# A hybrid block of state-space scan, attention and experts on one core: GpSimd's arithmetic moved to transfers and VectorE, a third state buffer, and the two state products reordered

## The chip, the cores and the metric

The kernel runs on one core of a Trainium2 chip. The metric is the device time in microseconds (us) of one execution, the median of several runs. Smaller is better.

The core has TensorE (matrix products, called PE in the profile; PEld is its weight load), VectorE (DVE), ScalarE (ACT), GpSimd (POOL) and SyncE (SP). Each runs its own list of instructions strictly in order, and waits on semaphores that the others raise. SP and GpSimd also issue DMA transfers.

## The reference, cut to what matters

Four layers over x of 8 batches, 1024 positions, 128 channels, each on a normalised x and added back to it: a selective state-space layer, a mixture of 8 experts, an attention of a closed form, and the same experts again.

```python
def _L0_attn_a_ref(x, ...):          # D_INNER 256, D_STATE 16
    xn = layernorm(x) * ln_g + ln_b
    xi, z = split(einsum('bsd,ed->bse', xn, in_w))
    xs = silu(causal_conv4(xi) + conv_b)
    xp = einsum('bsd,ed->bse', xs, xproj_w)
    delta = softplus(xp[..., :1] * dt_w[:, 0] + dt_b)
    Bm, Cm = xp[..., 1:17], xp[..., 17:]
    # for each of 16 states n, along the positions t:
    #   h[t] = exp(delta[t] * A[n]) * h[t-1] + delta[t] * Bm[t, n] * xs[t]
    #   y[t] += h[t] * Cm[t, n]
    y = (y + xs * D) * silu(z)
    return einsum('bse,de->bsd', y, out_w) + residual

x = x + _L0_attn_a_ref(_layernorm(x), ...)
x = x + _L0_ffn_ref(_layernorm(x), router_w, w1, w2)      # top 2 of 8 experts, gelu
x = x + _L0_attn_b_ref(_layernorm(x), Wqkv, temp, Wout, bout)
x = x + _L0_ffn_ref(_layernorm(x), router_w, w1, w2)
```

## The kernel before, in words

**Pipeline over batches.** The program has a prologue and then 11 steps i = 0 to 10. In step i the state-space scan of batch i runs, with the first experts (FFN1) of batch i-1, the attention of batch i-2, the second experts (FFN2) of batch i-3, and the preparation ("prep": layernorm, projections, convolution, delta) of batch i+1. Steps 0 to 7 have a scan; 8 to 10 are a tail of experts and attention. Experts of FFN2 start in step 3, those of FFN1 in step 1. In the code `has(i, lag)` says whether batch i-lag exists, and h, m, p stand for the lags 1, 2 and -1.

**Slots.** A step has eight slots, B0 to B3 (FFN2 groups) and A0 to A3 (FFN1 groups). A slot carries two of the 16 states, n0 and n1, and one group of two experts. On TensorE a slot is eight units, 0 to 7: each unit issues one `spread` and then a pair of `expert_in` products (units 0 to 3) or one `expert_out` (units 4 to 7), and then what `chains` adds at that unit (convolution, transposes, projections, `prep_z` for the gate z).

**A state on VectorE** is three parts, each on 128 partitions x 2 x 1024: `times_b` (du x B into the state buffer hs, in two halves of 512 positions), `scan` (the recurrence, in place, two instructions), and `times_c` (hs x C, in place, two halves). B and C come as rows that TensorE spreads over all partitions into three PSUM banks, bc_bank: a `spread` fills one bank for one half product, so that there are four uses of a bank in each state and eight in a slot. `spread` of a use waits until the use three before it has freed its bank (`bc_free`); with AHEAD = 1 a unit issues the spread of the next use. So in unit k TensorE waits for VectorE's use k-2, and stands still with all that is behind it.

**Sum over states.** GpSimd issues an accumulating transfer of 1 MB (`sum_states`: ypost += hs) after each `times_c`; hs has two buffers, so `times_b` of state j waits until the sum of state j-2 has landed (`hc_added`). GpSimd also issues the accumulating transfers of the experts' outputs (`add_expert`), and computes: `gate_y` (ypost x silu(z), two halves, at the start of B0), `add_bias` (A0), and two-part sums for delta (`soft_large` in A1, `soft_small` in A2). Its instructions too are in order.

**ScalarE** computes gelu and weighting for the experts, exp for the decays dA (three buffers), and in slot A2 the four `z_silu` of batch i+1, between two loads of activation tables (`silu_set`, `exp_ln_set`). In B0, right after the gelus, it computes the reciprocal root of the layernorm of batch i+1 (`prep_rsqrt`), for which VectorE's `prep_norm` waits late in B0.

## Time and profile before

| | |
|---|---|
| runs | 2056.22, 2061.23, 2060.27 us; median 2060.27 us |
| profiled execution | 2062.03 us, of which the span from first to last instruction is 2060.3 us |
| busy in the span | PE 1689.5 us (82%), DVE 1606.8 us (78%), ACT 1297.3 us (63%), POOL 511.6 us (25%) |
| mean granted TensorE clock | 0.889 of full speed |
| steps 0 to 7, first `times_b` to the next step's | 171.5, 188.7, 217.7, 226.4, 231.7, 228.9, 229.9, 190.6 us |
| tail, steps 8 to 10 | 295.9 us |

A busy share over the whole span mixes three situations: a start in which only the scan and the preparation run, the full steps 3 to 6 of about 229 us each, and the tail without a scan. The steps have to be read one by one. Matmuls overlap each other, so a busy PE is not PE at its peak.

### The profile page before, as it was taken

The numbers are of one execution on the slowest core, as the hardware profiler recorded it, in microseconds if no ns is written. First come the engines' busy times: TensorE is split into PE (matmuls) and PEld (weight loads), VectorE is DVE, ScalarE is ACT, GpSimd is POOL, SyncE is SP. The second block draws the span as 40 slices with busy tenths as digits, with TensorE's granted clock in tenths as the row PEclk, the third lists the DMA queues.
The fourth block names the chain that finished last, engine by engine and source line by source line (L and its number), as shares of the span: only waits on it lengthen the run. The fifth ranks groups of instructions, "written<-read, shape, count | busy, mean of one in ns | idle before, by whom it ended". The sixth has DMA issues, their size and how long they took to land. (4 is left out here: it accounts for less than half of the span.)

```text
span 2060.3 us, 21024 instructions
## 1 busy us (share of the span) xinstructions
PE 1689.5 (82%) x7218; PEld 1003.8 (49%) x7218; DVE 1606.8 (78%) x2247; ACT 1297.3 (63%) x2317; POOL 511.6 (25%) x445
## 2 busy tenths in 40 slices
PE   5464368866888999789987999799978998999987
PEld 2121133543454655554554655454555555676665
DVE  2799999889898988897889988997888999323220
ACT  1544425753657767576857677575857676676766
POOL 0001310350125213331225113331225222222212
PEclk9575568976889999999989999899989999999999
DMA  3155445664555757466656666465646776443334
GB/s 84 36 117 102 92 94 106 123 132 97 103 97 100 141 113 138 92 120 120 123 98 115 131 121 130 92 123 112 123 88 127 143 153 123 82 77 57 62 67 78
DMA packets 83674, 218.03 MB, mean 106 GB/s; under 512 B 7229, under 2 KB 33904, under 8 KB 67184
## 3 DMA queue, kind: packets, MB, share of 16 engines
q0 software_dynamic: 55296, 201.35, 51.8%
q1 hardware_dynamic: 28272, 15.34, 2.6%
q8 instruction: 58, 0.95, 0.2%
q14 instruction: 48, 0.39, 0.1%
HBM read 11.14 MB, written 4.19 MB: 7 GB/s over the span
## 5 line engine op out<-in xcount | busy, mean ns | idle before, releaser
L817 DVE TENSOR_TENSOR_SCAN hs<-dA,hs 128x1024 f32<-128x1024 f32 x256 | 607.6, 2415 | 3.1
L1141 PE MATMUL ffn_bank<-fnT,w1s 128*128 128x512 f32 x1024 | 546.9, 660 | 49.4 <-ACT hid L569 34.2
L1153 PE MATMUL ffn_bank<-w2s,hid 128*128 128x128 f32 x4096 | 525.5, 285 | 0.0
L1153 PEld LDWEIGHTS ffn_bank<-w2s,hid 128*128 128x128 f32 x4096 | 489.0, 196 | 54.5 <-issue 54.5
L1105 PE MATMUL bc_bank<-bcs,sel 64*128 64x512 f32 x512 | 279.7, 554 | 235.3 <-DVE hs L828 201.5
L569 ACT ACTIVATE hid<-ffn_bank 128x512 f32<-128x512 f32 x512 | 296.0, 597 | 187.3 <-PE ffn_bank L1141 185.8
L433 POOL DMA_DIRECT2D xres<-wout_tmp x256 | 243.1, 994 | 681.1 <-ACT wout_tmp L562 634.0
L562 ACT ACTIVATE wout_tmp<-ffn_bank,wt 128x128 f32<-128x128 f32 x1024 | 290.8, 380 | 141.7 <-PE ffn_bank L1153 138.2
L807 DVE TENSOR_TENSOR hs<-du,bc_bank 128x1024 f32<-128x1024 f32 x256 | 303.2, 1216 | 78.6 <-PE bc_bank L1105 77.7
L1105 PEld LDWEIGHTS bc_bank<-bcs,sel 64*128 64x128 f32 x512 | 104.0, 206 | 486.4 <-DVE hs L828 224.3
L406 POOL DMA_DIRECT2D ypost<-hs x128 | 117.2, 916 | 820.2 <-DVE hs L828 812.6
L828 DVE TENSOR_TENSOR hs<-hs,bc_bank 128x1024 f32<-128x1024 f32 x256 | 301.5, 1217 | 19.7 <-PE bc_bank L1105 15.6
L1141 PEld LDWEIGHTS ffn_bank<-fnT,w1s 128*128 128x128 f32 x1024 | 184.9, 201 | 269.9 <-issue 166.9
L527 ACT ACTIVATE dA<-delta,Aneg 128x2048 f32<-128x2048 f32 x128 | 256.4, 2011 | 22.3 <-DVE hs L817 12.2
L1075 PE MATMUL prep_bank<-xnT,tapw 128*128 128x512 f32 x256 | 135.4, 678 | 3.2 <-ACT ypost L479 2.3
L591 ACT ACT_TABLE_LOAD x85 | 109.1, 1283 | 2.3 <-PEq L1278 0.8
L479 ACT ACTIVATE ypost<-prep_bank,cols 128x512 f32<-128x512 f32 x32 | 22.0, 687 | 128.6 <-PE prep_bank L1075 128.6
L1075 PEld LDWEIGHTS prep_bank<-xnT,tapw 128*128 128x128 f32 x256 | 53.8, 219 | 71.0 <-issue 65.0
L485 ACT ACTIVATE zs<-prep_bank 128x512 f32<-128x512 f32 x32 | 19.1, 598 | 101.9 <-PE prep_bank L1083 101.9
L647 ACT ACT_TABLE_LOAD x64 | 82.1, 1283 | 1.1
L1092 PE MATMUL prep_bank<-ypost,xpw 128*128 128x512 f32 (+1 forms) x128 | 70.5, 679 | 9.8 <-ACT delta L501 5.1
L413 POOL TENSOR_TENSOR ypost<-ypost,zs 128x1024 f32<-128x1024 f32 x16 | 48.7, 3060 | 39.2 <-DMA ypost<-hs 39.2
(146 smaller groups left out, 1236.0 us busy)
## 6 DMA issues: line engine op xcount, KB each, us to landing
ypost<-hs POOLq DMA_DIRECT2D x128, 1024.0 KB, 7.1
xres<-wout_tmp POOLq DMA_DIRECT2D x256, 256.0 KB, 5.2
piX<-in_x SPq DMA_DIRECT2D x8, 512.0 KB, 6.5
xres<-in_x SPq DMA_DIRECT2D x8, 512.0 KB, 7.5
out<-xres SPq DMA_DIRECT2D x8, 512.0 KB, 3.2
w1s<-in_w SPq DMA_DIRECT2D x1, 1024.0 KB, 6.7
dA<-in_in_w SPq DMA_DIRECT2D x1, 256.0 KB
dA<-in_out_w SPq DMA_DIRECT2D x1, 128.0 KB
```

Of the source, the lines that this page charges most:

```text
L406: nc.gpsimd.dma_start(ypost[q][:, :, :], hs[n % 2][:, :, :], accum_op=ALU.add).then_inc(hc_added, 16)
L433: nc.gpsimd.dma_start(xb[:, half(th), :], wout_tmp[v][:, :, :], accum_op=ALU.add).then_inc(xr_added[th], 16)
L527: nc.scalar.activation(dA[(n + q) % 3][:, :, :], delta[q][:, :, :], ACT.Exp, scale=Aneg[:, n:n + 1]).then_inc(dA_ready, 1)
L562: last = nc.scalar.activation(wout_tmp[v][:, tb, :], ffn_bank[u % 3][:, tb * C:(tb + 1) * C], ACT.Copy, scale=wt[f][:, th * QB + tb, e:e + 1])
L569: nc.scalar.activation(hid[:, u // FC, u % FC, :], ffn_bank[u % 3][:, :], ACT.Gelu).then_inc(ffn_free[u % 3], 1)
L807: nc.vector.tensor_tensor(hs[n % 2][:, :, cols], du[q][:, :, cols], bc_bank[u % 3][:, :].unsqueeze(1).to_broadcast([P, DH, BANK]), ALU.mul ...
L817: last = nc.vector.tensor_tensor_scan(h[:, dh, :], dA[(n + q) % 3][:, dh, :], h[:, dh, :], 0.0, ALU.mult, ALU.add)
L828: nc.vector.tensor_tensor(h[:, :, cols], h[:, :, cols], bc_bank[u % 3][:, :].unsqueeze(1).to_broadcast([P, DH, BANK]), ALU.mult).then_inc( ...
L1075: last = nc.tensor.matmul(prep_bank[:, :], tapw[:, tap, dh * P:(dh + 1) * P], xnT[:, th * BANK + tap:th * BANK + tap + BANK], start=(tap = ...
L1105: nc.tensor.matmul(bc_bank[u % 3][:, :], sel[r, j:j + 1].to_broadcast([2 * NBC, P]), bcs[r, th * BANK:(th + 1) * BANK], start=True, stop=T ...
L1141: nc.tensor.matmul(ffn_bank[u % 3][:, :], w1s[:, e, fc * P:(fc + 1) * P], fnT[f][:, th * BANK:(th + 1) * BANK], start=True, stop=True).the ...
L1153: last = nc.tensor.matmul(ffn_bank[u % 3][:, tb * C:(tb + 1) * C], hid[:, v, fc, tb * P:(tb + 1) * P], w2s[:, e, fc, :], start=(fc == 0), ...
```

## The change

- GpSimd computes nothing any more after the constants are made. `gate_y` goes to VectorE, into slot B0 between `times_b` of the second state and `times_c` of the first. `add_bias` becomes an extra matmul on TensorE, of one row (a one times bout), ahead of each matmul of `project_out`. The two-part sums for delta become three accumulating transfers of 1 MB per batch, `add_delta` parts 0 and 1 in A1 and part 2 in A2 (for batch 0 VectorE sums, as before). [...]
- hs has three buffers instead of two, and zs (silu of z) one instead of two. With one, z of batch i can only be written when `gate_y` of batch i-1 has read the buffer: `prep_z` and `z_silu` move from slot A2 of the step before (for batch 0 from the prologue) to slot B0 of the batch's own step, `z_silu` behind a wait for `gated`, and ahead of `prep_rsqrt`.
- VectorE takes `times_b` of state j+1 between `scan` and `times_c` of state j. Bank uses are numbered through all batches in the new order (`b_use`, `c_use`); AHEAD is 3, since the first two uses are spent before step 0. In a slot VectorE's order is now scan n0, times_b n1, times_c n0, scan n1, times_b of the next slot's first, times_c n1. Counted from the slot's first use, unit k of TensorE still waits for use k-2.

```diff
         xnT = sb("xnT", [P, PAD + T])
         ypost = [sb(f"ypost{i}", [P, DH, T]) for i in range(2)]
-        zs = [sb(f"zs{i}", [P, DH, T]) for i in range(2)]
+        zs = sb("zs", [P, DH, T])
         delta = [sb(f"delta{i}", [P, DH, T]) for i in range(2)]
...
         xn = soft[:, 0, :].rearrange("p (b c) -> p b c", c=C)
         dA = [sb(f"dA{i}", [P, DH, T]) for i in range(3)]
-        hs = [sb(f"hs{i}", [P, DH, T]) for i in range(2)]
+        hs = [sb(f"hs{i}", [P, DH, T]) for i in range(3)]
...
+
+        def b_use(j, th):
+
+            return th if j == 0 else 2 * TH * j - TH + th
+
+        def c_use(j, th):
+
+            return 2 * TH * j + (2 * TH if j < NS * NB - 1 else TH) + th
...
-            def soft_large(b, q):
-
-                pool.wait_ge(soft_ready, b + 1)
-                nc.gpsimd.tensor_tensor(delta[q][:, :, :], delta[q][:, :, :], du[q][:, :, :], ALU.add).then_inc(pool_prep, 1)
-
...
+            def add_delta(b, q, part):
+
+                if part == 0:
+                    pool.wait_ge(soft_ready, b + 1)
+                else:
+                    pool.wait_ge(delta_added, 16 * (3 * (b - 1) + part))
+                if part == 2:
+                    pool.wait_ge(rest_signed, b)
+                src = soft if part == 1 else du[q]
+                nc.gpsimd.dma_start(delta[q][:, :, :], src[:, :, :], accum_op=ALU.add).then_inc(delta_added, 16)
 
...
+                        if slot == "A1" and has(i, -1):
+                            add_delta(i + 1, 1 - q, j)
+                        if slot == "A2" and j == 0 and has(i, -1):
+                            add_delta(i + 1, 1 - q, 2)
...
+            def sign_rest(b, q):
+
+                act.wait_ge(soft_one, b + 1)
+                nc.scalar.activation(du[q][:, :, :], du[q][:, :, :], ACT.Copy, scale=-1.0).then_inc(rest_signed, 1)
...
-                    silus = {"B2": (1, 2), "B3": (3,), "A2": (0, 1, 2, 3)}.get(slot, ()) if p else ()
-                    silu = z_silu if slot == "A2" else conv_silu
+                    silus = {"B2": (1, 2), "B3": (3,)}.get(slot, ()) if p else ()
+                    if slot == "B0" and has(i, 0):
+                        silus = (0, 1, 2, 3)
...
                     if silus:
                         silu_set()
-                        if slot == "A2" and h:
+                        if slot == "B0" and h:
 
                             act.wait_ge(gated, rows(i, 1) * TH + TH)
                         for k in silus[:early]:
-                            silu(i + 1, 1 - q, k)
-                        if mslot == "A2" and m:
-                            norm_turned(i, LN_FFN2, 0)
+                            silu(k)
                     if silus and experts:
                         weigh_expert(i, f, g, 0)
                     for k in silus[early:]:
-                        silu(i + 1, 1 - q, k)
-                    if silus and mslot == "A2" and m:
-                        norm_turned(i, LN_FFN2, 1)
+                        silu(k)
                     exp_ln_set()
                     if slot == "B0" and p:
                         prep_rsqrt(i + 1)
...
+                        if slot == "A2" and n % 2 == 0 and p:
+                            sign_rest(i + 1, 1 - q)
...
             def times_b(b, q, n):
                 j = NS * b + n
 
-                if j >= 2:
-                    dve.wait_ge(hc_added, (j - 1) * 16)
+                if j >= 3:
+                    dve.wait_ge(hc_added, (j - 2) * 16)
...
+            def gate_y(i, q):
+
+                dve.wait_ge(hc_added, rows(i, 1) * NS * 16 + NS * 16)
+                for th in range(TH):
+                    cols = slice(th * BANK, (th + 1) * BANK)
+                    nc.vector.tensor_tensor(ypost[q][:, :, cols], ypost[q][:, :, cols], zs[:, :, cols],
+                                            ALU.mult).then_inc(gated, 1)
...
-                dve.wait_ge(biased, rows(i, 2) + 1)
...
+            times_b(0, 0, 0)
...
-                    if has(i, 0):
+                    if has(i, 0) and n < NS:
                         part(i, q, n)
+                    if has(i, 0) and n == NS and p:
+                        part(i + 1, q1, 0)
...
-                    state(times_b, n0)
+                    state(scan, n0)
...
-                    state(scan, n0)
+                    state(times_b, n0 + 1)
+                    if slot == "B0" and h:
+                        gate_y(i, q1)
                     if slot == "B3" and h:
                         route_top(h_step, i, 0)
                     state(times_c, n0)
...
-                    state(times_b, n1)
+                    state(scan, n1)
                     if mslot == "A0" and m:
                         head_weights(a_step, i)
                     if slot == "B1" and h:
                         norm(h_step, xh, i, LN_FFN1)
-                    state(scan, n1)
+                    if slot == "A3" and p:
+                        prep_du(i + 1, q1)
+                    state(times_b, n1 + 1)
                     if slot == "B0" and p:
                         prep_norm(m_step, i + 1, q1)
                     if slot == "B0" and h:
                         residual(i, 0)
-                    if slot == "A3" and p:
-                        prep_du(i + 1, q1)
...
+            def spread(u):
+
+                into, th = (u - TH) // TH % 2 == 0 or u < TH, u % TH
...
+                pe.wait_ge(bc_free, 1 + max(u - 2, 0))
...
+                    nc.tensor.matmul(side_bank[:, tb * C:(tb + 1) * C], sel[0:1, 0:1].bitcast(F32).to_broadcast([1, P]),
+                                     boutr[0:1, :], start=True, stop=False)
                     last = nc.tensor.matmul(side_bank[:, tb * C:(tb + 1) * C], wch[:, tok], woutw[:, :],
-                                            start=True, stop=True)
+                                            start=False, stop=True)
...
+                if has(i, 0) and slot == "B0" and 3 <= unit < 7:
+                    prep_z(i, unit - 3)
...
-                    if slot == "A2" and 3 <= unit < 7:
-                        prep_z(i + 1, unit - 3)
...
-            AHEAD = 1
+            AHEAD = 3
...
+                        ahead = 8 * len(SLOTS) * i + 8 * s + unit + AHEAD
+                        first = 0 if ahead == AHEAD else ahead
+                        for use in range(first, min(ahead + 1, SPREADS)):
+                            spread(use)
```

Below, rows are instructions in program order on one engine, `out<-in`, with buffer numbers where they matter; a line number is that of the file in question.

VectorE in slot B0 of step 5, before, from the first product of the slot: du x B, scan, times C, next du x B, next scan, then `prep_norm` (from mt<-mr) for batch 6:

```order
L807 TENSOR_TENSOR hs0<-du1,bc_bank0 128x2x512
L807 TENSOR_TENSOR hs0<-du1,bc_bank1 128x2x512
L817 SCALAR_TENSOR_TENSOR hs0<-dA1,hs0 128x1024 x2
L828 TENSOR_TENSOR hs0<-hs0,bc_bank2 128x2x512
L828 TENSOR_TENSOR hs0<-hs0,bc_bank0 128x2x512
L807 TENSOR_TENSOR hs1<-du1,bc_bank1 128x2x512
L807 TENSOR_TENSOR hs1<-du1,bc_bank2 128x2x512
L817 SCALAR_TENSOR_TENSOR hs1<-dA2,hs1 128x1024 x2
L743 TENSOR_TENSOR mt<-mr 128x16
```

The same place in the changed kernel, from the slot's first scan; L841 is `gate_y`, L740 the start of `prep_norm`:

```order
L820 SCALAR_TENSOR_TENSOR hs2<-dA2,hs2 128x1024 x2
L810 TENSOR_TENSOR hs0<-du1,bc_bank1 128x2x512
L810 TENSOR_TENSOR hs0<-du1,bc_bank2 128x2x512
L841 TENSOR_TENSOR ypost0<-ypost0,zs 128x2x512 x2
L832 TENSOR_TENSOR hs2<-hs2,bc_bank0 128x2x512
L832 TENSOR_TENSOR hs2<-hs2,bc_bank1 128x2x512
L820 SCALAR_TENSOR_TENSOR hs0<-dA0,hs0 128x1024 x2
L810 TENSOR_TENSOR hs1<-du1,bc_bank2 128x2x512
L810 TENSOR_TENSOR hs1<-du1,bc_bank0 128x2x512
L740 TENSOR_TENSOR mt<-mr 128x16
```

The product with B of the following state now stands between a scan and the product with C that reads it, and `prep_norm` follows that product instead of a scan.

ScalarE in slot B0 of step 5, before: after the eight gelus (hid) the exp and log tables are loaded and `prep_rsqrt` (L462, L464) runs, then the weighting of the experts and the decays:

```order
L569 ACTIVATE hid<-ffn_bank 128x512 x8
L591 ACT_TABLE_LOAD
L462 ACTIVATE mr<-mq 128x16
L464 ACTIVATE mr<-mr 128x16
L562 ACTIVATE wout_tmp<-ffn_bank,wt 128x128 x4
L527 ACTIVATE dA<-delta,Aneg 128x2048
```

and in the changed kernel, where L474 is `z_silu` and L451, L453 are `prep_rsqrt`:

```order
L564 ACTIVATE hid<-ffn_bank 128x512 x8
L589 ACT_TABLE_LOAD
L474 ACTIVATE zs<-prep_bank 128x512 x2
L557 ACTIVATE wout_tmp<-ffn_bank,wt 128x128 x4
L474 ACTIVATE zs<-prep_bank 128x512 x2
L586 ACT_TABLE_LOAD
L451 ACTIVATE mr<-mq 128x16
L453 ACTIVATE mr<-mr 128x16
L522 ACTIVATE dA<-delta,Aneg 128x2048
```

The reciprocal root now stands behind the fourth `z_silu`, which waits for TensorE's fourth `prep_z` in unit 6 of the slot.

GpSimd in slots A1 and A2 of a full step, before (the transfers of states and experts, and three sums):

```order
L406 DMA ypost<-hs 128x2048
L433 DMA xres<-wout_tmp 128x512 x2
L390 TENSOR_TENSOR delta<-delta,du 128x2048
L406 DMA ypost<-hs 128x2048
L433 DMA xres<-wout_tmp 128x512 x2
L406 DMA ypost<-hs 128x2048
L433 DMA xres<-wout_tmp 128x512 x2
L395 TENSOR_TENSOR soft<-soft,du 128x2048
L397 TENSOR_TENSOR delta<-delta,soft 128x2048
```

and in the changed kernel:

```order
L426 DMA xres<-wout_tmp 128x512 x2
L405 DMA delta<-du 128x2048
L415 DMA ypost<-hs 128x2048
L426 DMA xres<-wout_tmp 128x512 x2
L405 DMA delta<-soft 128x2048
L415 DMA ypost<-hs 128x2048
L426 DMA xres<-wout_tmp 128x512 x2
L405 DMA delta<-du 128x2048
L415 DMA ypost<-hs 128x2048
```

Each of the three sums has become a transfer on the same queue as the sums over states; the last one waits for `sign_rest`, with the next sum over states behind it.

## Rows read from the trace of the kernel before

**Rows 1.** Stretches, steps 0 and 5: length, busy per engine, PEclk, DMA share, GB/s.

```profile
78.70:250.20 171.50, 81.56 (x128) 29.57 (x128) 166.75 (x133) 73.32 (x66) 29.35 (x19) 0.62 0.47 96
...
1114.70:1343.60 228.90, 205.71 (x901) 122.75 (x900) 202.22 (x278) 157.40 (x286) 66.82 (x54) 0.94 0.61 117
```

**Rows 2.** Waits of VectorE and of TensorE in step 5: us, times, longest.

```profile
DVE hs L807 <- PE bc_bank L1105: 13.1, 5, 4.5
...
PE bc_bank L1105 <- DVE hs L828: 15.3, 5, 6.0
```

**Rows 3.** VectorE's groups, whole span: count | busy us, mean ns | idle before.

```profile
L817 DVE TENSOR_TENSOR_SCAN hs<-dA,hs 128x1024 f32<-128x1024 f32 x256 | 607.6, 2415 | 3.1
...
L743 DVE TENSOR_TENSOR ft<-fr 128x8 f32<-128x8 f32 x24 | 22.1, 921 | 8.9 <-ACT fr L464 8.8
...
L881 DVE TENSOR_SCALAR gate<-gap 128x8 f32<-128x8 f32 x16 | 12.0, 748 | 10.8 <-ACT gap L540 10.8
...
L744 DVE TENSOR_TENSOR ft<-ft,fq 128x8 f32<-128x8 f32 x24 | 9.0, 375 | 0.8
...
L883 DVE TENSOR_TENSOR gate<-gap,gate 128x8 f32<-128x8 f32 x16 | 6.8, 426 | 0.6
```

**Rows 4.** VectorE in order of time, A2 and A3 of step 5: start, us.

```profile
1281.01 4.33 DVE L743 TENSOR_TENSOR ft<-fr 128x8 f32<-128x8 f32 x1
1285.38 0.17 DVE L744 TENSOR_TENSOR ft<-ft,fq 128x8 f32<-128x8 f32 x1
...
1306.68 1.22 DVE L807 TENSOR_TENSOR hs<-du,bc_bank 128x1024 f32<-128x1024 f32 x1 [1.50 <-PE bc_bank L1105]
1310.70 1.22 DVE L807 TENSOR_TENSOR hs<-du,bc_bank 128x1024 f32<-128x1024 f32 x1 [2.81 <-PE bc_bank L1105]
...
1315.01 8.74 DVE L817 TENSOR_TENSOR_SCAN hs<-dA,hs 128x1024 f32<-128x1024 f32 x2
```

**Rows 5.** GpSimd in order of time, the same stretch.

```profile
1280.46 4.84 POOL L390 TENSOR_TENSOR delta<-delta,du 128x2048 f32<-128x2048 f32 x1
...
1316.43 5.18 POOL L395 TENSOR_TENSOR soft<-soft,du 128x2048 f32<-128x2048 f32 x1
1321.68 6.39 POOL L397 TENSOR_TENSOR delta<-delta,soft 128x2048 f32<-128x2048 f32 x1
```

**Rows 6.** VectorE in order of time, one undisturbed state of step 0.

```profile
100.00 2.34 DVE L807 TENSOR_TENSOR hs<-du,bc_bank 128x1024 f32<-128x1024 f32 x2
102.37 4.48 DVE L817 TENSOR_TENSOR_SCAN hs<-dA,hs 128x1024 f32<-128x1024 f32 x2
106.88 2.35 DVE L828 TENSOR_TENSOR hs<-hs,bc_bank 128x1024 f32<-128x1024 f32 x2
109.15 2.35 DVE L807 TENSOR_TENSOR hs<-du,bc_bank 128x1024 f32<-128x1024 f32 x2
```

**Rows 7.** TensorE in order of time, step 5: B0 units 4 and 5; A2's fourth `prep_z`.

```profile
1124.93 0.50 PE L1105 MATMUL bc_bank<-bcs,sel 64*128 64x512 f32 x1 [1.26 <-DVE hs L828]
1125.36 2.05 PE L1153 MATMUL ffn_bank<-w2s,hid 128*128 128x128 f32 x16
1127.34 0.49 PE L1105 MATMUL bc_bank<-bcs,sel 64*128 64x512 f32 x1
...
1305.12 1.02 PE L1083 MATMUL prep_bank<-xnT,zw 128*128 128x512 f32 x2
```

**Rows 8.** ScalarE in order of time: B0's table load and `prep_rsqrt`; A2's fourth `z_silu`.

```profile
1124.33 1.28 ACT L591 ACT_TABLE_LOAD   x1
...
1125.87 0.21 ACT L464 ACTIVATE mr<-mr 128x16 f32<-128x16 f32 x1
...
1306.18 0.60 ACT L485 ACTIVATE zs<-prep_bank 128x512 f32<-128x512 f32 x1 [3.11 <-PE prep_bank L1083]
```

**Rows 9.** The sums over states (L406), issue to landing.

```profile
DMA to landing us min/median/max: 6.9/7.1/9.4
```

**Rows 10.** DMA queue of GpSimd: packets, MB, share of 16 engines.

```profile
q0 software_dynamic: 55296, 201.35, 51.8%
```

123 lines of the change are left out of this document (52 added, 71 removed).

## The prediction

> **What bounds the kernel now.** I read the page's engine totals first (they stand in the table above): no engine is full, so the total cannot say who sets the time, and I went to the busy times step by step. In step 0 VectorE is busy 166.75 of 171.5 us and TensorE 81.6: VectorE alone sets the pace. In step 5, which stands for steps 3 to 6, VectorE has 202 and TensorE 206 us of 229, at a granted clock of 0.94 [rows 1]: the two take turns. Then the waits of that step: VectorE waits 13.1 + 3.1 us for spread banks, and TensorE waits 15.3 us for VectorE to free a bank [rows 2]. They hold each other through three banks. TensorE's extra work lies in B1 to A0 (convolution, projections, logits), so there TensorE is late. In A1 to B0 VectorE has the extra work, and TensorE waits. What VectorE loses in A1 to B0 is therefore on the path, in B2, B3 and A0 of the full steps it is not.
>
> The third view is VectorE's groups, read for their mean. `scan` takes 2415 ns in the mean, but an undisturbed pair takes 4.48 us [rows 3, 6]. The order of time shows where the excess comes from: a scan pair of 8.74 us in A3, an 8-element-wide product of 4.33 us in A2 whose neighbour takes 0.17 [rows 4]. Each lies under a GpSimd sum: that product ends at 1285.34, GpSimd's sum at 1285.30 [rows 4, 5]. GpSimd is the least busy of the four and waits for the others, but its arithmetic stops VectorE.
>
> **The change part by part, against the profiled 2062.0 us.**
>
> *GpSimd's arithmetic goes: -70 us.* The excess, group by group, over undisturbed instructions [rows 3, 4, 6]: scans 607.6 - 128 x 4.48 = 34; L743 22.1 - 24 x 0.17 = 18; L881 12.0 - 16 x 0.17 = 9.3; L744 4.9; L883 4.1 (same base). Sum 70.5. All of it lies in A2, A3 and B0, or in step 0, where VectorE sets the pace, so I take it whole. Transfers are all that is left on GpSimd.
>
> The Trainium skill has the mechanism ("SBUF — State Buffer", section "Who interferes with whom"): a VectorE instruction with two SBUF inputs and a GpSimd instruction that reads SBUF exclude each other, and the second blocks until the first ends. [...] I keep the measured excess.
>
> *z leaves A2: -21 us.* In A2 TensorE runs four `prep_z` of about 1 us [rows 7] among its units, and VectorE then waits 1.50 and 2.81 us for spreads [rows 4]. Without them, and without the 4.2 us stop that let TensorE fall behind, nothing in A2 is late: 4.3 us in each of steps 2 to 6.
>
> *New order of the products: -21 us.* Undisturbed, a state takes 9.15 us from product to product [rows 6]. A scan starts 0.03 us after the product that it reads has ended, and the product with C 0.03 us after the scan. But an independent product starts 0.08 us before its predecessor ends (106.88 + 2.35 against 109.15). In the new order both joins are of the independent kind: 0.22 us per state. Of 128 states I drop 32, those in B2, B3 and A0 of steps 3 to 6 (24), where TensorE is late, and the eight of step 1's A slots: 96 x 0.22 = 21. Bounds: 0 and 28.
>
> *`gate_y` on VectorE: +16 us.* Two halves of 128x1024 elements cost what two products cost, 2.34 us [rows 6], in steps 1 to 7. It also waits for the last sum over states. That lands 7.1 us after its issue, 9.4 at worst [rows 9]; a scan and a product (6.8 us) and the prep's statistics stand before it, so I take no wait (bounds 0 to 2.6 us a step).
>
> *z enters B0, ahead of the reciprocal root: +31 us.* This is what is late next. `prep_norm` now comes right behind `times_b` and waits for `prep_rsqrt`, which is queued on ScalarE behind the fourth `z_silu`, which waits for `prep_z` in TensorE's unit 6, which starts only when VectorE has done the first half of that same `times_b` (use k-2). From there: spread and expert product 2.41 us (1124.93 to 1127.34), `prep_z` to the start of its silu 1.06 (1305.12 to 1306.18) [rows 7, 8], silu 0.60, table load and root 1.75 (1124.33 to 1126.08) [rows 8], two hand-overs of 0.05: 5.9 us. VectorE covers 1.1 with the second half, and idles 4.8 us in each of steps 3 to 6. In steps 0 to 2 there is no expert product in B0 (spread alone 0.43): 2.8 us at full clock, 4.3 with TensorE's parts doubled, as at the lower of its two clock levels; step 0 was granted 0.62 in the mean [rows 1]. I take 4. Step 7 has no `prep_norm`. 4 x 4.8 + 3 x 4 = 31. Behind the waiting `prep_norm` stand `residual` and `times_c`, and behind those the next slot, so nothing makes it good.
>
> *Three transfers for delta: 0.* A megabyte takes 5.3 us of the 16 DMA engines (51.8% of 2060.3 us over 201.35 MB [rows 10]); three per batch are 16 us more in a step that uses 0.61 of them [rows 1]. The third buffer hides it. Before, two products and a scan (9.1 us) lay between `times_c` and the next `times_b` on that buffer. Now two scans, a product with B and one with C lie there, 2 x 4.48 + 4.7 = 13.6 us, against 7.1 for a sum, or about 12.4 with one `add_delta` ahead of it in the queue. Part 2 waits for `sign_rest`, one ScalarE pass over 128x2048; it ends early in A3, and `prep_du` comes two scans later.
>
> *The rest: +4 us.* The bias row is at most as dear as the 8 matmul passes of its `project_out`, half of an expert product's 16 in 2.05 us [rows 7]: 2 us per batch on TensorE. In A1 VectorE covers it, in the tail's two attentions nobody does: 4 us. `add_bias` was hidden.
>
> Sum: -70 - 21 - 21 + 16 + 31 + 4 = **-61 us**, 2001 for an execution like the profiled one. That one was 1.8 us above the median of the runs, so **1999 us**.
>
> **The rivals.**
>
> *TensorE takes it back (2047).* If the full steps stay at 229 us, since TensorE's 206 and its starts after waits leave no room, then the gains there are void: 50 of the stops (8.4 us a step by the two rows above, and an estimated half as much from the smaller ones), 17 of z, 9 of the joins, and the costs of `gate_y` and B0 (28) hide too. That is -61 + 76 - 28 = -13. For it: TensorE's 0.90 share of step 5. Against it: TensorE waits 15.3 us for VectorE in that step.
>
> *The root is not late (1968).* If TensorE's unit 6 is earlier than the banks allow, the 31 us stay away. Nothing in the rows speaks for it, but the wait itself was never seen.
>
> *The transfers show (2110, slower).* If the longer queue makes each added transfer's 5.3 us a wait of VectorE, by a sum that lands later than the 13.6 us, then 7 x 3 x 5.3 = 111 us come on top: +50. It decides from 55% of that on. For it: GpSimd issues in order, and a sum can sit behind an `add_delta` that waits. Against it: the worst landing in 128 was 9.4 us. The Trainium skill speaks for this one: in "SBUF — State Buffer", the trap that VectorE blocks DMA, GpSimd cannot write descriptors while VectorE is in a two-port mode, and these transfers are of that kind. No row here shows a sum slowed that way.
>
> *The stops stay (2069, slower).* If writing descriptors stops scans as arithmetic does, the 70 us remain: +9. Against it: in a full step GpSimd issues 48 transfers (16 sums, 32 experts' outputs), and three arithmetic sums alone account for 8.4 us of excess; if issues stopped scans too, the excess would be far larger.
>
> **How the numbers follow.** Chances: forecast 0.52 (own range 1980 to 2025: joins 0 to 28, `gate_y`'s wait up to 18, B0 12 us either way), TensorE 0.16, no late root 0.13, transfers 0.11, stops 0.05, anything else 0.03. The first three reach from 1968 less a little to 2047 and a little more: 1962 to 2050, with 0.81. What a measurement can tell from no change is 0.3%, 6 us. Faster: the first three and the 0.03, less 0.03 for a TensorE case that comes to nothing: 0.81. Slower: 0.15. Same: 0.04.
>
> **What would show it.** Scan pairs of 4.5 us everywhere; step 0 near 161 us; steps 3 to 6 near 217; in B0 an idle stretch of 4 to 5 us before `prep_norm`, put down to ScalarE's root; no wait of `times_b` for a sum. I am wrong if `times_b` waits for hc_added, if the full steps stay at 229, or if ScalarE, blocked in B0 for `gated`, starves TensorE of free expert banks.

## The result and the profile after

The changed kernel takes 2109.49 us (median of four runs, 2097.37 to 2113.77) against 2058.49 for the kernel before: a ratio of 1.024, 95% interval 1.021 to 1.027. It is slower by some 50 us; forecast was 1999. The page of the changed kernel, engine totals and five of the costliest groups (busy, mean ns | idle before, releaser):

```profile
PE 1742.7 (83%) x7346; PEld 1034.8 (49%) x7346; DVE 1529.1 (73%) x2263; ACT 1306.1 (62%) x2323; POOL 351.0 (17%) x421
...
L1162 PE MATMUL ffn_bank<-fnT,w1s 128*128 128x512 f32 x1024 | 554.5, 667 | 70.0 <-ACT hid L564 61.0
L820 DVE TENSOR_TENSOR_SCAN hs<-dA,hs 128x1024 f32<-128x1024 f32 x256 | 571.8, 2275 | 7.9 <-ACT dA L522 7.0
...
L1126 PE MATMUL bc_bank<-bcs,sel 64*128 64x512 f32 x512 | 282.4, 557 | 229.0 <-DVE hs L810 209.3
...
L832 DVE TENSOR_TENSOR hs<-hs,bc_bank 128x1024 f32<-128x1024 f32 x256 | 303.4, 1215 | 71.8 <-PE bc_bank L1126 70.9
...
L810 DVE TENSOR_TENSOR hs<-du,bc_bank 128x1024 f32<-128x1024 f32 x256 | 299.9, 1209 | 20.1 <-PE bc_bank L1126 15.9
```

VectorE is busy 78 us less than before and the kernel is slower all the same. The scan's mean fell from 2415 to 2275 ns, so the stops under GpSimd's sums are gone [rows 3]. VectorE now waits 70.9 us for the spreads of the product with C (15.6 before) and 15.9 us for those of the product with B (77.7 before), so in all it waits no longer for spreads than it did. TensorE is busy 53 us more. Steps 0 and 5 by stretches, first scan to first scan (length, busy of PE, PEld, DVE, ACT, POOL, PEclk, DMA share, GB/s):

```profile
81.10:242.80 161.70, 84.44 (x128) 30.29 (x128) 153.15 (x132) 73.17 (x65) 16.38 (x19) 0.58 0.60 122
1124.60:1359.80 235.20, 211.76 (x917) 126.61 (x916) 189.56 (x280) 159.23 (x288) 43.96 (x51) 0.94 0.66 128
```

Step 0 fell from 171.5 to 161.7 us, as forecast (161). Step 5 rose from 228.9 to 235.2 [rows 1], where 217 was forecast: VectorE works 12.7 us less there, and has 45.6 us without work instead of 26.7. Where VectorE and TensorE wait in step 5 (us, times, longest):

```profile
DVE hs L832 <- PE bc_bank L1126: 13.2, 7, 6.3
DVE mt L740 <- ACT mr L453: 10.6, 1, 10.6
...
PE bc_bank L1126 <- DVE hs L810: 9.6, 5, 3.2
PE ffn_bank L1162 <- ACT hid L564: 8.1, 3, 5.0
```

TensorE's wait for the product with C (15.3 us [rows 2]) has become one of 9.6 us for the product with B, L810. The 10.6 us are `prep_norm` waiting for the root, forecast at 4.8. The place, slot B0 of step 5, in order of time on VectorE, ScalarE and TensorE:

```profile
1140.46 1.20 DVE L810 TENSOR_TENSOR hs<-du,bc_bank 128x1024 f32<-128x1024 f32 x1
1142.18 1.22 DVE L810 TENSOR_TENSOR hs<-du,bc_bank 128x1024 f32<-128x1024 f32 x1 [0.53 <-PE bc_bank L1126]
1153.97 0.17 DVE L740 TENSOR_TENSOR mt<-mr 128x16 f32<-128x16 f32 x1 [10.56 <-ACT mr L453]
...
1126.95 3.19 ACT L541 ACTIVATE xres<-xres,xscale 128x128 f32<-128x128 f32 x8
1130.16 1.28 ACT L638 ACT_TABLE_LOAD   x1
...
1151.56 0.60 ACT L474 ACTIVATE zs<-prep_bank 128x512 f32<-128x512 f32 x1 [2.67 <-PE prep_bank L1099]
1152.18 1.28 ACT L586 ACT_TABLE_LOAD   x1
...
1132.10 2.08 PE L1162 MATMUL ffn_bank<-fnT,w1s 128*128 128x512 f32 x2 [5.04 <-ACT hid L564]
...
1148.19 0.50 PE L1126 MATMUL bc_bank<-bcs,sel 64*128 64x512 f32 x1
1148.61 2.05 PE L1174 MATMUL ffn_bank<-w2s,hid 128*128 128x128 f32 x16
1150.50 1.02 PE L1099 MATMUL prep_bank<-xnT,zw 128*128 128x512 f32 x2
```

From unit 6 (1148.19) to `prep_norm` it is 5.8 us, the chain that the prediction added up to 5.9. But unit 6 does not start when VectorE has freed its bank (1140.46 + 1.20): TensorE comes 6.5 us later. It stood still for 5.04 us up to 1132.10, because ScalarE, behind its A3 work and a table load, had not emptied an expert bank. This stop is not peculiar to the changed kernel. A kernel of the next section, `old_order`, which takes 2061 us, has it too, with 4.88 us, and there too it is 5.8 us from unit 6 to `prep_norm`. `prep_norm` waits 6.1 us there and 10.6 here; what separates the two is the scan of 4.5 us that stands ahead of it in the old order.

### The profile page after: what moved, and what is told of

Its sections match the earlier page's. It is cut to its first block, busy times and chain, and to the rows that moved or that the text cites. A ratio compares the mean times of both kernels' runs of the same rounds, so it can differ in the third digit from the quotient of the medians.

```text
span 2108.8 us, 21264 instructions
## 1 busy us (share of the span) xinstructions
PE 1742.7 (83%) x7346; PEld 1034.8 (49%) x7346; DVE 1529.1 (73%) x2263; ACT 1306.1 (62%) x2323; POOL 351.0 (17%) x421
## 4 chain that ended last, share of the span: by engine, by line
PE 42%; DVE 23%; issue 12%; ACT 11%; DMA 11%; POOL 1%; POOLq 0%; DVEq 0%; ACTq 0%
PE ffn_bank L1174 13%; PE ffn_bank L1162 11%; DVE hs L820 9%; DMA ypost<-hs 8%; PE prep_bank L1091 5%; PE bc_bank L1126 4%; DVE hs L810 4%; ACT wout_tmp L557 3%; DVE hs L832 3%; DMA xres<-wout_tmp 3%; ACT dA L522 2%; PE prep_bank L1108 1%; ACT L638 1%; PE prep_bank L1099 1%; ACT L586 1%
## 5 line engine op out<-in xcount | busy, mean ns | idle before, releaser
L1162 PE MATMUL ffn_bank<-fnT,w1s 128*128 128x512 f32 x1024 | 554.5, 667 | 70.0 <-ACT hid L564 61.0
L820 DVE TENSOR_TENSOR_SCAN hs<-dA,hs 128x1024 f32<-128x1024 f32 x256 | 571.8, 2275 | 7.9 <-ACT dA L522 7.0
L1174 PE MATMUL ffn_bank<-w2s,hid 128*128 128x128 f32 x4096 | 535.8, 288 | 0.0
L1174 PEld LDWEIGHTS ffn_bank<-w2s,hid 128*128 128x128 f32 x4096 | 498.1, 199 | 55.4 <-issue 55.4
L426 POOL DMA_DIRECT2D xres<-wout_tmp x256 | 235.8, 929 | 853.8 <-ACT wout_tmp L557 795.3
L832 DVE TENSOR_TENSOR hs<-hs,bc_bank 128x1024 f32<-128x1024 f32 x256 | 303.4, 1215 | 71.8 <-PE bc_bank L1126 70.9
L810 DVE TENSOR_TENSOR hs<-du,bc_bank 128x1024 f32<-128x1024 f32 x256 | 299.9, 1209 | 20.1 <-PE bc_bank L1126 15.9
L474 ACT ACTIVATE zs<-prep_bank 128x512 f32<-128x512 f32 x32 | 19.1, 598 | 74.5 <-PE prep_bank L1099 70.1
L748 DVE BATCH_NORM_STATS2 fstat<-xres 128x6 f32<-128x128 f32 x192 | 39.3, 278 | 19.5 <-DMA xres<-wout_tmp 19.2
```

The source lines that it names most:

```text
L426: nc.gpsimd.dma_start(xb[:, half(th), :], wout_tmp[v][:, :, :], accum_op=ALU.add).then_inc(xr_added[th], 16)
L810: nc.vector.tensor_tensor(hs[j % 3][:, :, cols], du[q][:, :, cols], bc_bank[u % 3][:, :].unsqueeze(1).to_broadcast([P, DH, BANK]), ALU.mul ...
L820: last = nc.vector.tensor_tensor_scan(h[:, dh, :], dA[j % 3][:, dh, :], h[:, dh, :], 0.0, ALU.mult, ALU.add)
L832: nc.vector.tensor_tensor(h[:, :, cols], h[:, :, cols], bc_bank[u % 3][:, :].unsqueeze(1).to_broadcast([P, DH, BANK]), ALU.mult).then_inc( ...
L1162: nc.tensor.matmul(ffn_bank[u % 3][:, :], w1s[:, e, fc * P:(fc + 1) * P], fnT[f][:, th * BANK:(th + 1) * BANK], start=True, stop=True).the ...
L1174: last = nc.tensor.matmul(ffn_bank[u % 3][:, tb * C:(tb + 1) * C], hid[:, v, fc, tb * P:(tb + 1) * P], w2s[:, e, fc, :], start=(fc == 0), ...
```

## The experiments

Eighteen kernels, each compared with the kernel before on the same chip (whose medians there lie between 2057.68 and 2059.55 us). First a ladder, in which each rung adds one part of the change to the one above it:

| kernel | median, us | ratio to before, 95% interval |
|---|---|---|
| before | 2058 | |
| pool_bias_dve: GpSimd only issues; bias added on VectorE | 2019.91 | 0.981 (0.979 to 0.984) |
| pool_only: bias as a row on TensorE | 2054.39 | 0.997 (0.9965 to 0.9984) |
| old_order: z in B0, one gate buffer, three state buffers | 2060.63 | 1.000 (0.998 to 1.002) |
| the changed kernel: new order, three ahead | 2109.49 | 1.024 (1.021 to 1.027) |

**root_first**: the roots ahead of z in B0.

```diff
+                    if slot == "B0" and p:
+                        exp_ln_set()
+                        prep_rsqrt(i + 1)
                     if silus:
                         silu_set()
...
                     exp_ln_set()
-                    if slot == "B0" and p:
-                        prep_rsqrt(i + 1)
```

> The changed kernel with one move: in B0 ScalarE computes the roots (prep_rsqrt) right after the slot's gelus, ahead of the wait for gated and the four z_silus; one more table load. Theory A (z's place ahead of the roots is the whole loss): VectorE's idle time before prep_norm, 10.6 us in the full steps, falls to 2 us or less, some 60 us over the seven steps come back, 2050 (2035 to 2065). Theory B (the new order makes ScalarE and TensorE come one scan later against VectorE in every slot, and z is a part only): the idle time before prep_norm falls by half at most, 2080 to 2100, and B2's waits for spreads stay at some 13 us a step. Theory C (the handed-over work, transfers of delta and bias on TensorE, is the loss): within 0.5% of 2109.

2094.65 us, 15 less, in the range of theory B. The wait before `prep_norm` is gone, and in the full steps the next one took its place. VectorE in order of time, step 5:

```profile
1125.99 0.17 DVE L741 TENSOR_TENSOR mt<-mr 128x16 f32<-128x16 f32 x1
...
1137.45 0.69 DVE L851 TENSOR_TENSOR xres<-xres,side_bank 128x512 f32<-128x512 f32 x1 [8.22 <-PE side_bank L1139]
```

`residual` waits 8.22 us for the projection, which TensorE issues in the same unit 6. So in the full steps the root was a symptom: the late one is TensorE. Step 5 takes 236.5 us, no less than before the move; the profiled execution gains in steps 0 to 2, 21 us together. Theory A falls.

**old_order**: the old order of the scan chain, all else as changed.

```diff
-            return th if j == 0 else 2 * TH * j - TH + th
+            return 2 * TH * j + th
...
-            return 2 * TH * j + (2 * TH if j < NS * NB - 1 else TH) + th
+            return 2 * TH * j + TH + th
...
-                    state(scan, n0)
+                    state(times_b, n0)
...
-                    state(times_b, n0 + 1)
+                    state(scan, n0)
...
-            AHEAD = 3
+            AHEAD = 1
```

> The changed kernel with the old order of the scan chain alone (product with B, scan, product with C; the spreads numbered so, one ahead); z stays in B0, GpSimd issues transfers only, three state buffers. Theory A: z's wait stays and the cheaper product is lost: 2110 to 2135. Theory B: the lateness of ScalarE and TensorE goes, unit 6 of B0 is on time again, B2 loses its 13.6 us of waits for spreads: 2040 to 2070. Theory C: 2105 to 2135.

2060.63: the order alone costs 49 us, theory B's range. (AHEAD 1 here and 3 in the changed kernel are the same distance, counted from the slot's first use.) In the profiled executions steps 3 to 6 make 26 us of it: 937.3 us against 911.3. TensorE's waits in these four steps, first the changed kernel, then old_order (us, times, longest):

```profile
PE bc_bank L1126 <- DVE hs L810: 40.3, 21, 3.2
PE ffn_bank L1162 <- ACT hid L564: 31.8, 12, 5.0
...
PE ffn_bank L1157 <- ACT hid L564: 35.6, 12, 4.9
...
PE bc_bank L1121 <- DVE hs L832: 4.6, 8, 0.8
```

TensorE waits no longer for ScalarE than in old_order, but 36 us longer for a spread bank. VectorE's waits for spreads are not what grew: they are 66.8 us in these steps of the changed kernel and 74.0 in old_order.

**pool_only**: the old order, z back in A2, two state and two gate buffers (against old_order).

```diff
-        zs = sb("zs", [P, DH, T])
+        zs = [sb(f"zs{i}", [P, DH, T]) for i in range(2)]
...
-        hs = [sb(f"hs{i}", [P, DH, T]) for i in range(3)]
+        hs = [sb(f"hs{i}", [P, DH, T]) for i in range(2)]
...
-                    if slot == "B0" and has(i, 0):
-                        silus = (0, 1, 2, 3)
```

> The kernel before with only the work of GpSimd handed over (three transfers add up delta, ScalarE turns the remainder's sign, the bias goes into the sums on TensorE, VectorE multiplies y by z): old order, two state buffers, two gate buffers, z in A2. Theories A and B agree: the stretched instructions go (-70) and gate_y (+16) and the bias (+4 to +12) come: 2005 to 2020. Theory C: the gain is eaten by transfers and bias, 2058 or more.

2054.39: the handover gives 5 us, where A and B said about 45. A and B had left out TensorE; C had named the bias and the transfers. TensorE's groups for the bias row and for the product it goes with, and slot A1 of step 5 (columns as above):

```profile
L1208 PE MATMUL side_bank<-woutw,wch 128*128 128x128 f32 x128 | 34.0, 350 | 0.0
L1206 PE MATMUL side_bank<-boutr,sel 1*128 1x128 f32 x128 | 32.5, 335 | 3.0 <-DVE xres L957 3.0
...
1245.50:1276.70 31.20, 30.93 (x129) 20.87 (x128) 28.36 (x55) 20.38 (x36) 6.87 (x8) 0.84 0.77 149
```

The bias is 32.5 us of TensorE, and A1 is now TensorE's: busy 30.93 of 31.20 us. The transfers show too, as long as there are two state buffers: `times_b` waits for a sum over states nine times here, 31.5 us in all (12.8 of them in step 1, 2.6 in step 5). In the kernel before it never does, and in old_order, which has three buffers, neither.

**z_a2_half**: z back in A2 under the new order (against the changed kernel; the moves of `prep_z` and `z_silu` as in pool_only).

```diff
-        zs = sb("zs", [P, DH, T])
+        zs = [sb(f"zs{i}", [P, DH, T], mybir.dt.bfloat16) for i in range(2)]
```

> The changed kernel with z back in A2 and two gate buffers, which fit beside three state buffers only in bfloat16: the gate is kept in half precision, so the output is less exact; the new order and GpSimd's transfers stay. Theory A: B0 loses its 10.6 us wait, A2 takes back some 5 us a step: 2060 to 2075. Theory B: B0 gains 5 us at most, B2's waits stay: 2085 to 2110. Theory C: 2100 to 2115.

2130.74, slower still by 21 and above all three ranges: z in B0 is not the loss.

**pool_bias_dve and after_bias_dve**: the bias off TensorE, added on VectorE at the end of A0 (the same edit to pool_only and to the changed kernel).

```diff
-                    nc.tensor.matmul(side_bank[:, tb * C:(tb + 1) * C], sel[0:1, 0:1].bitcast(F32).to_broadcast([1, P]),
-                                     boutr[0:1, :], start=True, stop=False)
...
                     if mslot == "A0" and m:
+                        add_bias(i, xm)
                         head_max(a_step, i)
```

> The kernel with GpSimd's work handed over and nothing else (pool_only, 2054), with the bias taken off TensorE: VectorE adds it at the end of A0, where it waits 5.6 us for the head logits. Theory D (TensorE is what bounds the full steps and the tail: it is busy 0.94 of steps 3 to 6, against 0.90 before, and the bias's 128 records take 32.5 us of it): each full step and the tail lose some 3 to 5 us, 2020 to 2038. Theory C (the three transfers that add up delta hold the kernel up): 2048 to 2060. Theory E (VectorE's chain of scans bounds the full steps, as the prediction had it): 2052 to 2058, since the addition lies in a wait.

> The changed kernel with the bias taken off TensorE in the same way. Theory D: 20 to 35 us less than 2109, 2075 to 2090. Theory B alone (the new order couples VectorE and TensorE with too little slack, and the bias is not on that path): 2095 to 2109. Theory C: 2105 to 2112.

2019.91 and 2088.80: 34 and 21 us less, as theory D has it. The same slot A1 of pool_bias_dve:

```profile
1238.60:1267.80 29.20, 24.99 (x113) 16.71 (x112) 28.24 (x52) 20.41 (x36) 6.44 (x8) 0.88 0.76 146
```

TensorE falls to 24.99 us, and VectorE (28.24 of 29.20) bounds the slot. The gain does not lie where D put it, though: each full step is only 0 to 3 us shorter, since later slots give it back; step 7 loses 9 and the tail 7 us.

**pool_delta_dve and pool_bias_delta_dve**: delta summed on VectorE in A2, no transfers for it (the same edit to pool_only and to pool_bias_dve).

```diff
-                        if slot == "A1" and has(i, -1):
-                            add_delta(i + 1, 1 - q, j)
...
+                nc.vector.tensor_tensor(delta[q][:, :, :], delta[q][:, :, :], du[q][:, :, :], ALU.add).then_inc(pool_prep, 1)
...
+                nc.vector.tensor_tensor(soft[:, :, :], soft[:, :, :], du[q][:, :, :], ALU.subtract).then_inc(pool_prep, 1)
...
+                nc.vector.tensor_tensor(delta[q][:, :, :], delta[q][:, :, :], soft[:, :, :], ALU.add).then_inc(delta_ready, 1)
```

> pool_only with delta summed by three additions on VectorE in A2, and no transfer for it: 2.1 us each, 6.4 us a step on an engine that is busy 0.85 of the full steps; ScalarE no longer turns a sign. Theory D: VectorE's extra work lies beside TensorE in the full steps and shows in steps 0 to 2 alone, 2050 to 2070. Theory C: the transfers gone give back 2025 to 2040. Theory E: 45 us more, 2090 to 2105.

> The fastest so far (pool_bias_dve, 2020) with delta summed on VectorE in A2 and no transfer for it. Theory D by the difference of pool_delta_dve and pool_only (2050 against 2054): 2012 to 2020. If VectorE's 6.4 us a step show now that TensorE has less to do: 2025 to 2040.

2050.30 and 2026.37: four less, at the edge of D's range, and six more, in the range of its alternative. 22 MB of transfers fewer change next to nothing, and theory C's range is missed. A price of the transfers this is not: the swap takes away the 31 us in which `times_b` waited for sums, and gives VectorE 47 us more of work. In the new order, or with three state buffers, it was not run.

**order_only**: the new order on the kernel before, with the edits of the change for `times_b`, `scan`, `times_c`, `spread` and `sum_states`, three state buffers and the gate in half precision.

> The kernel before with the new order of the scan chain alone: three state buffers, spreads three ahead; GpSimd keeps its arithmetic, the bias and the product with z; z stays in A2 in two gate buffers, kept in half precision so that they fit, so the output is less exact. Theory E (VectorE's time per state decides, as the prediction had it): 0.22 us for each of 96 states less, 2030 to 2045. Theory B (the order puts the slot's side work a scan later, and TensorE's demand for banks with it): 40 to 80 us more, as between old_order (2061) and the changed kernel (2109), and between pool_only (2054) and z_a2_half (2131): 2095 to 2140.

2210.36, 152 more: the direction of theory B, twice its size. Between order_only and z_a2_half the handover is worth 80 us, in the old order 5. That GpSimd's stops are dearer in the order that leaves less slack is one reading, not shown: pool_only, unlike z_a2_half, also has the 31.5 us of waits for sums.

**side_first, ahead_1, ahead_2**: the scan behind the side work; spreads one or two ahead (against the changed kernel).

```diff
-                    state(scan, n0)
                     if mslot == "A2" and m:
                         norm(a_step, xm, i, LN_FFN2)
...
+                    state(scan, n0)
                     state(times_b, n0 + 1)
```

```diff
-            AHEAD = 3
+            AHEAD = 2
```

> The changed kernel with the scan that opens a half slot put behind that half slot's first side work (norms, head_softmax, route_top, head_weights, prep_du) and not ahead of it; order within the scan chain, banks and three spreads ahead stay. Theory B1 (the loss is that the side work comes a scan, 4.5 us, later than TensorE and ScalarE want it): half or more of the 49 us comes back, 2060 to 2085. Theory B2 (the loss is that TensorE asks for the third bank before VectorE's scan frees it): 2100 to 2125, since the scan only comes later against the spreads.

> The changed kernel with the spreads two uses ahead and not three, so that TensorE asks one unit later for a bank that VectorE must have freed. Theory B, in the form that TensorE's waits for the product with B (9.6 us in step 5) delay the experts: these waits fall, 2085 to 2100. Theory B, in the form that VectorE has to come a scan earlier in any case: the wait moves to VectorE, which then waits for its spreads, 2105 to 2130. Theories C and D: within 0.5% of 2109.

> The changed kernel with spreads one ahead. Two ahead gave 2093, with TensorE's waits for the product with B down from 9.6 to 6.2 us in step 5 and VectorE's waits for spreads up from 13 to 28 us. Theory B2: TensorE's waits go altogether and this gains again, 2075 to 2090. Theory B1: VectorE's waits rise by as much, 2090 to 2110.

2238.65, 2092.86 and 2158.26. side_first went against both of its theories: TensorE's waits for L810 rise from 209 to 311 us. That is B2's direction at far more than its size, but not B2 alone, since VectorE's waits inside the side work grow as well, with no scan ahead to cover them (for the routing logits from 41.9 to 71.5 us). ahead_2 lies in the range of its first form, ahead_1 in neither of its ranges: with fewer ahead the wait changes sides. Waits over the whole span of ahead_1:

```profile
PE bc_bank L1126 <- DVE hs L810: 121.5, 53, 17.2
...
DVE hs L832 <- PE bc_bank L1126: 245.4, 115, 6.2
```

TensorE waits 88 us less and VectorE 174 us more for these products than in the changed kernel. Three, two, one ahead give 2109, 2093, 2158: no number is free of both. VectorE's side shows in slot B2, where TensorE has the convolution besides. VectorE of the changed kernel in order of time, step 5:

```profile
1189.44 1.19 DVE L810 TENSOR_TENSOR hs<-du,bc_bank 128x1024 f32<-128x1024 f32 x1
1192.15 1.22 DVE L810 TENSOR_TENSOR hs<-du,bc_bank 128x1024 f32<-128x1024 f32 x1 [1.52 <-PE bc_bank L1126]
1194.99 1.22 DVE L832 TENSOR_TENSOR hs<-hs,bc_bank 128x1024 f32<-128x1024 f32 x1 [1.62 <-PE bc_bank L1126]
1197.26 1.22 DVE L832 TENSOR_TENSOR hs<-hs,bc_bank 128x1024 f32<-128x1024 f32 x1 [1.04 <-PE bc_bank L1126]
...
1205.81 1.22 DVE L810 TENSOR_TENSOR hs<-du,bc_bank 128x1024 f32<-128x1024 f32 x1 [1.83 <-PE bc_bank L1126]
1208.28 1.22 DVE L832 TENSOR_TENSOR hs<-hs,bc_bank 128x1024 f32<-128x1024 f32 x1 [1.25 <-PE bc_bank L1126]
1215.84 1.22 DVE L832 TENSOR_TENSOR hs<-hs,bc_bank 128x1024 f32<-128x1024 f32 x1 [6.34 <-PE bc_bank L1126]
```

and of old_order, the same slot:

```profile
1163.90 2.35 DVE L832 TENSOR_TENSOR hs<-hs,bc_bank 128x1024 f32<-128x1024 f32 x2
1166.17 1.21 DVE L810 TENSOR_TENSOR hs<-du,bc_bank 128x1024 f32<-128x1024 f32 x1
1171.39 1.22 DVE L810 TENSOR_TENSOR hs<-du,bc_bank 128x1024 f32<-128x1024 f32 x1 [4.00 <-PE bc_bank L1121]
1172.64 4.47 DVE L820 TENSOR_TENSOR_SCAN hs<-dA,hs 128x1024 f32<-128x1024 f32 x2
1177.15 1.22 DVE L832 TENSOR_TENSOR hs<-hs,bc_bank 128x1024 f32<-128x1024 f32 x1
1181.42 1.22 DVE L832 TENSOR_TENSOR hs<-hs,bc_bank 128x1024 f32<-128x1024 f32 x1 [3.05 <-PE bc_bank L1121]
```

Between two scans four halves with spreads follow each other, in either order: two with B and two with C in the new one, two with C and two with B in the old one. VectorE takes each in 1.2 us, TensorE brings one per unit, 2.3 us and more, and three banks can't hold four: 13.6 us of waits, and 7.1 in old_order. The order's loss is not here, though. TensorE works through this slot without a stop in both kernels, in 28.5 us from its first spread to that of the next slot.

How TensorE comes to wait shows in slot B1. VectorE and TensorE of the changed kernel, step 5, from the end of `residual` (the adding of the scan layer's projection, with which B0 was late):

```profile
1161.79 4.47 DVE L820 TENSOR_TENSOR_SCAN hs<-dA,hs 128x1024 f32<-128x1024 f32 x2
1166.18 1.62 DVE L748 BATCH_NORM_STATS2 fstat<-xres 128x6 f32<-128x128 f32 x8
...
1168.77 2.35 DVE L810 TENSOR_TENSOR hs<-du,bc_bank 128x1024 f32<-128x1024 f32 x2
...
1170.05 0.49 PE L1126 MATMUL bc_bank<-bcs,sel 64*128 64x512 f32 x1 [2.96 <-DVE hs L810]
```

and of old_order, the same place:

```profile
1133.47 2.35 DVE L810 TENSOR_TENSOR hs<-du,bc_bank 128x1024 f32<-128x1024 f32 x2
1135.74 1.64 DVE L748 BATCH_NORM_STATS2 fstat<-xres 128x6 f32<-128x128 f32 x8
...
1138.34 4.47 DVE L820 TENSOR_TENSOR_SCAN hs<-dA,hs 128x1024 f32<-128x1024 f32 x2
...
1138.66 0.50 PE L1121 MATMUL bc_bank<-bcs,sel 64*128 64x512 f32 x1
```

The spread shown is that of unit 2, which waits for the slot's first product with B. In old_order a late VectorE does this product at once, and the side work's statistics and the scan come behind it, so unit 2 does not wait. In the changed kernel scan and statistics stand ahead of the product, 7.0 us, and TensorE stands still for 2.96 us. All five waits of the 9.6 us in step 5 end at such a product. This is read from the rows; a kernel with the new order in which the side work alone stands behind the product with B was not run.

**new_two_three, new_two_four, old_two_three, old_two_four**: two banks for the experts, three or four for the spreads, in either order. The edit from three to four:

```diff
-        bc_bank = [ps(f"bc_bank{i}", [P, BANK]) for i in range(3)]
+        bc_bank = [ps(f"bc_bank{i}", [P, BANK]) for i in range(4)]
...
-                pe.wait_ge(bc_free, 1 + max(u - 2, 0))
+                pe.wait_ge(bc_free, 1 + max(u - 3, 0))
...
-                nc.tensor.matmul(bc_bank[u % 3][:, :], sel[r, row:row + 1].to_broadcast([2 * NBC, P]),
+                nc.tensor.matmul(bc_bank[u % 4][:, :], sel[r, row:row + 1].to_broadcast([2 * NBC, P]),
```

> The changed kernel with two banks for the experts instead of three, and three banks for the spreads as it has: the control for the next run. The experts have less room, so the time lies above 2109 by an amount that neither theory gives.

> The changed kernel with two banks for the experts and the bank so freed given to the spreads, four in all; three uses ahead and the order stay. Theory B3 (the new order takes four halves of spreads in a row, product with B and product with C, and three banks hold only three, so that either TensorE waits for a bank or VectorE for the fourth spread): the time falls to within 20 us of old_two_three, so some 30 us or more below new_two_three; TensorE's waits for the product with B, 209 us in the changed kernel, fall below 100. Theory B1 (the side work of a slot comes a scan later, whatever the banks): within 12 us of new_two_three, some 40 us above old_two_three.

> The kernel old_order (2061) with two banks for the experts and three for the spreads. Both theories: some 50 us below new_two_three, as old_order lies below the changed kernel; less, if the experts' banks have become what holds every slot up.

> The kernel old_two_three (2087) with the bank that new_two_four got: four for the spreads, still one use ahead. With four banks the new order fell by 39, to 2114. Theory B3 (only the new order lacks a bank): within 10 us of 2087. Rival (a fourth bank helps either order alike, by taking away TensorE's waits for the product with C, 120 us in old_two_three): 2040 to 2065, and then the banks say nothing of the order.

2153.46 and 2114.38 in the new order, 2086.75 and 2079.28 in the old. The fourth bank is worth 39 us to the new order and 7 to the old one, which is within B3's 10. So with two expert banks a fourth spread bank takes 32 of the order's 67 us away. It missed B3's range for the new order all the same: TensorE still waits 164.5 us for L810, not under 100, and 35 us remain. Nor does B3's reason hold, since the old order too takes four halves in a row. And the bank's gain is hardly in the full steps: in the profiled executions steps 0 to 2 fall from 576.6 to 556.5 us, steps 3 to 6 only from 951.0 to 946.6, although TensorE's waits for L810 there fall from 35.3 to 14.8. (The profiled execution of new_two_three is 10 us faster than its median, so 10 of the 39 us can't be placed.) The 35 us lie in the full steps (236.6, 238.7, 235.6, 235.7 us against 228.8, 228.7, 228.8, 225.7), not in steps 0 and 1, which are 1.6 us faster each. In step 5 the wait for the root is 9.7 us there and 6.1 in old_two_four, and TensorE's wait for a spread bank 4.9 us and none; what makes the 35 was not taken apart.

**best_ahead_2**: pool_bias_dve with spreads two ahead (AHEAD 1 to 2).

> The fastest so far (pool_bias_dve, 2020; old order) with the spreads two uses ahead and not one. VectorE's waits for spreads, 19 us in step 5, fall, and TensorE's waits for banks rise from 1.6 us. Theory D: VectorE's waits lie beside TensorE's full slots, so within 0.5%, 2010 to 2030. If TensorE's waits cost more: 2035 to 2060.

2156.34, 136 us more for one unit, above both ranges. Theory D had both engines' waits hidden; TensorE's for the product with C rise from 128.4 to 271.2 us over the span. How early TensorE asks for a bank matters as much as any work in this kernel.

**best_z_b0**: old_order with the bias on VectorE and the roots first (both edits above).

> The kernel old_order (2061; old order, z in B0, three state buffers) with the bias on VectorE, as in pool_bias_dve (2020), and with the roots ahead of z in B0, as in root_first. By the sum of the parts: 34 less for the bias and 6.1 us of wait in each of four steps and less in three others, 1995 to 2015. If the wait only moves to the residual behind the projection, as it did in root_first, where 15 of some 50 us came back: 2015 to 2030.

2006.35, ratio 0.975 (0.973 to 0.976): the fastest, 51 us below before, and as the sum of the parts had it. With the order out of the way the moved root pays: 54 us below old_order, of which 34 are the bias by the pair above, so by difference some 20 the root, which was not run alone in this order. `residual` still waits 4.9 us in step 5.

## Why the prediction was wrong

**GpSimd's arithmetic (-70), with `gate_y` (+16): -54 forecast, -38 measured** (pool_bias_dve). The mechanism is right: every stop went; the 8-element product fell from 22.1 us in all to 3.7, with the scan as above. What failed is "I take it whole". VectorE bounds some slots and TensorE others: in pool_bias_dve step 5 is 224.3 us long with VectorE busy 192.2 and TensorE 208.3, so of 10 us that VectorE gained in that step 4.6 arrived. That was the TensorE rival, in part. In part it is also the two state buffers of that kernel, with which `times_b` waits 31.0 us for sums. `gate_y` cost 18.8 us, and in the changed kernel waited 14.9 for the last sum in three waits: inside the bound over the whole (18), but one of them took 12.1, where 2.6 was the most for a step.

**z (-21 in A2, +31 in B0): +10 forecast, +6 measured** between pool_only and old_order, a difference within a few us of its uncertainty. The third state buffer is in it, which takes 31.5 us of waits for sums away, so z alone may cost more; that was not taken apart. In step 5 A2 and A3 together are 4.8 us shorter and B0 is 8.3 longer; the wait before `prep_norm` is 6.1 us in old_order. In the changed kernel it is 10.6: the chain was right, and its start was not, as TensorE was behind, in old_order as well.

**The new order (-21): +49 measured.** This is the step that failed and decided the result. The prediction counted what VectorE's joins save, gave TensorE's wait for banks no term, and passed the spreads with the sentence that unit k still waits for use k-2. The number stayed and the instruction behind it changed: a use that used to come before a scan comes after it. In step 0, where TensorE has no experts, the joins gained half of the forecast 3.5 us: 161.7 us against 163.4 in old_order. In the full steps 6.5 us a step were lost, and TensorE's waits for a bank rose from 4.6 to 40.3 us over the four. That the order costs 49 us is shown, and so is where TensorE waits. That this wait is the whole loss is not: with two expert banks a fourth spread bank took 20 us of it away in these steps, and 4 came back. What else holds the full steps up, and what makes the other 23 us of the 49, stays open.

**The bias (+4 with the tail): +34 measured in the old order, 21 in the new.** Sized wrongly twice: the row takes 4.1 us of TensorE per batch (32.5 / 8) and not 2, as a pass of it takes 0.25 us (32.5 / 128) where that of an expert product, by which it was sized, takes 0.13 (2.05 / 16); and A1 does not cover it, being TensorE's own slot once the stops are gone.

**Three transfers (0): right, and for the reason given**, the third buffer: `times_b` never waits for a sum in old_order and once in the changed kernel, 2.5 us; with two buffers (pool_only) it waits 31.5 us. The rival that gave 2110 because of them has the measured time by chance, for its cause, a wait of `times_b` for a late sum, is these 2.5 us. The Trainium skill, "SBUF — State Buffer", section "SBUF: two separate sides", warns that VectorE can hold up GpSimd's descriptors. No run here shows it: a sum lands 7.4 us after issue (median), 7.1 before [rows 9].

Of the signs named ahead, scan pairs, step 0 and, but for 2.5 us, the absent wait for sums came as said. Full steps of 235 us were beyond even "stay at 229", and the last sign (ScalarE starves TensorE of expert banks in B0) is there with 5.04 us, though already before the wait for `gated`, and in old_order as well.

Summed up: -38 + 34 + 6 + 49 = +51.

## What to carry to other kernels

Where two engines pass buffers to each other, an order is not priced by one engine's joins. For each wait of the producer write down which instruction frees the buffer, before and after, and what stands ahead of that instruction on the consumer's engine, side work included. Work that is moved to an engine with idle time is free only in the slots in which that engine is not the one that is waited for; a slot-by-slot table of busy shares tells which these are. A measured time that equals a rival's does not confirm the rival: look for its cause in the trace, or take it away.

## What the runs showed of the hardware

A matmul over one row was as dear as one over 128: 335 ns a record against 350 in pool_only, both in fp32 and 128 columns wide.

A GpSimd sum did not stop every VectorE instruction. In step 5 of the kernel before, the sum of 1321.68 us to 1328.07 [rows 5] follows one under which a scan pair took 8.74 us instead of 4.48. Beside it ran the product with C, which reads one operand from a bank in PSUM, in its undisturbed time:

```profile
1323.78 2.35 DVE L828 TENSOR_TENSOR hs<-hs,bc_bank 128x1024 f32<-128x1024 f32 x2
```

Of TensorE's clock: after the 5.04 us in which TensorE stood still in B0, its clock was granted at about half. Stretches of the changed kernel (columns as above):

```profile
1132.00:1138.50 6.50, 6.40 (x8) 2.01 (x8) 6.30 (x6) 2.22 (x5) 0.85 (x1) 0.51 0.00 0
1138.50:1150.00 11.50, 11.50 (x59) 7.29 (x59) 4.38 (x3) 5.91 (x11) 0.84 (x1) 1.00 0.58 114
```

At 0.51, the lower level of 1.2 GHz, four records of expert products took 3.69 us instead of 1.98, so a wait of 5 us cost TensorE some 3 us more behind it (an estimate: 1.7 us in these four records, the rest in the three ahead of them).
